# Delta rule: the next tile's feature products ahead of the group's transpose and first lane steps in VectorE's order

**Profiler page.** How to read it: one execution, slowest core, us unless ns; L and a number is a source line. 1 busy time by engine, 2 the same in 40 slices (tenths; PEclk the granted TensorE clock), 3 DMA queues, 4 the chain that set the end, 5 groups by cost and what they waited for, 6 DMA issues and landing times.

```text
span 692.2 us, 10367 instructions
## 1 busy us (share of the span) xinstructions
PE 493.6 (71%) x3856; PEld 372.0 (54%) x3856; DVE 428.0 (62%) x1007; ACT 268.3 (39%) x659; POOL 87.9 (13%) x118
## 2 busy tenths in 40 slices
PE   4963553489488678687776568865745499789996
PEld 2542442349122568564444356654644487469996
DVE  0468565786599665623378967986588624433465
ACT  0138502355544241257775645643400022323530
POOL 0010021020000001103333202311300001010002
PEclk9998555599699897967886778867855559799999
DMA  8991000000000000000000000000110006000000
GB/s 315 439 284 26 0 0 1 1 0 1 1 1 0 1 1 1 0 1 2 1 1 1 1 2 1 2 2 0 60 63 0 1 0 243 1 1 1 1 1 35
DMA packets 5009, 25.94 MB, mean 37 GB/s; under 512 B 736, under 2 KB 3040, under 8 KB 4192
## 3 DMA queue, kind: packets, MB, share of 16 engines
q1 hardware_dynamic: 4960, 25.29, 10.2%
HBM read 24.70 MB, written 0.59 MB: 37 GB/s over the span
## 4 chain that ended last, share of the span: by engine, by line
PE 44%; DVE 27%; ACT 13%; issue 12%; POOL 1%; DMA 1%; DVEq 1%; ACTq 0%; POOLq 0%; SPq 0%
PE ps L637 9%; ACT junk L1033 6%; PE ps L546 4%; PE ps L833 4%; PE ps L336 4%; PE ps L656 3%; PE ps L532 3%; DVE lower L1618 3%; DVE k L1616 2%; PE ps L569 2%; DVE regA L1507 2%; PE ps L845 2%; PE ps L671 2%; DVE regA L1541 2%; PE ps L737 2%
## 5 line engine op out<-in xcount | busy, mean ns | idle before, releaser
L671 PE MATMUL ps<-regW 128*32 128x64 f32 x1152 | 37.5, 256 | 42.0 <-issue 23.8
L1182 POOL TENSOR_TENSOR rstd<-rstd,mhalf 128x1 f32<-128x1 f32 x36 | 20.4, 568 | 329.7 <-DVE rstd L1480 329.7
L671 PEld LDWEIGHTS ps<-regW 128*32 128x32 f32 x1152 | 24.7, 126 | 65.7 <-issue 36.0
L1026 ACT ACTIVATE regW<-ps 128x512 f32<-128x512 f32 x72 | 42.1, 599 | 45.3 <-PE ps L656 45.0
L1033 ACT ACTIVATE junk<-regA 128x256 bf16<-128x256 f32 x144 | 58.1, 419 | 0.0
L656 PE MATMUL ps<-cst,regA 128*128 128x128 f32 x288 | 57.6, 342 | 0.0
L1559 DVE SCALAR_TENSOR_TENSOR regA<-ps,regW 128x1024 f32<-128x1024 f32 x36 | 41.8, 1218 | 25.4 <-ACT regW L1013 25.2
L656 PEld LDWEIGHTS ps<-cst,regA 128*128 128x128 f32 x288 | 39.4, 171 | 7.1 <-issue 3.1
L637 PE MATMUL ps<-rk,ball 128*128 128x65 f32 x144 | 26.7, 362 | 19.6 <-DVE rk L1636 19.6
L1541 DVE COPY_PREDICATED regA<-masks,ps 128x768 f32<-128x768 uint8 x45 | 40.5, 1034 | 0.2 <-DVE ball L1528 0.2
L569 PE MATMUL ps<-ball,regW 128*128 x256 | 33.7, 297 | 9.0 <-DVE ball L1545 6.0
(11 more groups left out here) (277 smaller groups left out, 1008.5 us busy)
## 6 DMA issues: line engine op xcount, KB each, us to landing
regW<-in_w SPq DMA_DIRECT2D x3, 2048.0 KB, 7.7
regW<-in_wd SPq DMA_DIRECT2D x1, 4096.0 KB, 20.9
regW<-in_wu SPq DMA_DIRECT2D x1, 4096.0 KB, 26.6
regA<-in_patches SPq DMA_DIRECT2D x2, 1296.0 KB, 10.3
regA<-in_tab SPq DMA_DIRECT2D x2, 1024.0 KB, 17.9
cst<-in_consts SPq DMA_DIRECT2D x1, 989.5 KB, 9.9
regA<-in_patches SPq DMA_DIRECT2D x1, 972.0 KB, 15.1
qkvw<-in_qkvw SPq DMA_DIRECT2D x1, 772.0 KB, 27.5
```

What stands on the lines that cost most here:

```text
L671: last = nc.tensor.matmul(dst, featT[:, h, v, t], both[:, :, t], start=(v == 0), stop=(v == 1))
L1026: nc.scalar.activation(featT[:, h, :, :], ps[:, o:o + 512].rearrange("p (v f) -> p v f", v=2), ACT.Copy).then_inc(S["ft_done"], 1)
```

**Old kernel.**

| what | value |
|---|---|
| profiled execution, time / span | 693.95 us / 692.2 us |
| granted TensorE clock, mean | 0.785 of full speed |
| PE busy | 493.6 us (71%) |
| DVE busy | 428.0 us (62%) |
| ACT busy | 268.3 us (39%) |
| chain that ended last: PE, DVE, ACT, issue | 44%, 27%, 13%, 12% |
| L1559 products, x36: busy; idle before | 41.8 us; 25.4 us, of it 25.2 us for the relu of L1013 |
| L1616 and L1618 row steps, x90 each: busy | 33.4 us and 36.8 us |
| L637 outputs matmuls on `rk`, x144: idle before, for the deltas of L1636 | 19.6 us |
| L1609 transpose to lanes, x3 | 1.97 us each (median) |

**Task.**

```python
q, k = dpfp(q), dpfp(k)            # relu(x), relu(-x), times itself rolled by 1 and 2, over its sum
def step(W, inp):
    qt, kt, vt, bt = inp
    v_old = einsum('bhd,bhde->bhe', kt, W)
    delta = bt * (vt - v_old)
    W = W + einsum('bhd,bhe->bhde', kt, delta)
    out = einsum('bhd,bhde->bhe', qt, W)
    return W, out
_, out = scan(step, W0, (q, k, v, beta))
out = SCALE * out / (denominator + EPS)
x = layernorm(h + out @ W_o.T)
```

**Modification.** In VectorE's loop `products(j + 1)` moves from behind the transpose to lanes and the pass's first part of row steps to ahead of them. No instruction is added, removed or altered. The order differs in passes 3, 4, 6 and 7 alone; in the other passes there is nothing to exchange.

```diff
@@ -1668,12 +1668,12 @@
                 b = j - LAG
                 if 1 <= j <= NT:
                     decayed_gram(j - 1)
+                if j + 1 < NT:
+                    products(j + 1)
                 if j in ends:
                     to_lanes(ends[j])
                 if j in STEPS:
                     solve_rows(*STEPS[j][0])
-                if j + 1 < NT:
-                    products(j + 1)
                 if 0 <= b < NT:
                     delta_of(b)
                 if b >= 1:
```

**Outcome.** New time over old: 1.0117, so slower.

The changed kernel took 703.13 us (median of 4 runs, 699.85 to 704.68); the kernel before took 695.74 us (median of 4 runs, 693.00 to 697.60). The ratio is 1.0117, with a 95% interval of 1.0085 to 1.0149: the change makes the kernel 7.4 us slower (5.9 to 10.4 us by the interval). The prediction of 707.0 us, 10.2 us above the before of then, had the direction and the mechanism. Its step of 10.2 us is 2.8 us above the measured 7.4 us, though still inside the interval.

The account below looks back on a forecast made before the run. VectorE was taken to set the pace where the change acts, TensorE waiting behind it. Net costs of 3.8 (pass 3), 5.2 (pass 6) and 1.3 us (pass 7), 10.3 us, on 696.8 us gave 707.0 us, range 702 to 711 us.

Parts of the forecast that it names:

- Main cause: Passes 3, 6 and 7: VectorE stands still until ScalarE's last relu ends, holes of 5.7, 5.6 and 1.3 us.
- Where it costs: Passes 3, 6 and 7 pay 3.8, 5.2 and 1.3 us; pass 4 loses nothing, its relu done at 373.7.
- What comes back: VectorE's later waits, for feature sums in pass 3, shrink: 1.94 us back in pass 3, 0.47 us in pass 6.
- Earlier products gain nothing: Products finish 1.75 (pass 3), 0.9 (pass 6), up to 6.8 us (pass 7) earlier; TensorE's next grams wait for VectorE anyway.
- The forecast's way to the other side: Next tile's features, not row steps, set the pace: 9.4 us off, about 687.4 us; faster by over 0.5%: 0.03.
- The size: Whole kernel: slower by 3.8 + 5.2 + 1.3 = 10.3 us; slower by over 0.5%: 0.90.
- The terms of passes 3 and 7: VectorE's hole in pass 3, 5.7 us less 1.94, costs 3.8 us; in pass 7 the hole costs 1.3 us.
- that of pass 6: VectorE's hole of 5.6 us less 0.47 us; 5.2 us reach TensorE's outputs, since the deltas come after both blocks.

**Why the prediction was right, and where it was too high.**

**Main cause: right.** The prediction was that the change, which puts the next tile's products ahead of the transpose to lanes and the row steps, makes VectorE stand still for ScalarE's last relu. It does. The row steps and the transpose to lanes, which wait for nothing but VectorE itself, filled that time before; now they queue behind products that can't start. In passes 3 to 7 VectorE's wait for the relu went from nothing to 5.18 + 5.77 + 2.48 = 13.4 us. With the relu made early in both orders, the kernel took 686.55 us with the row steps first and 687.13 us with the products first: 0.6 us apart, not 7.4. The products' 4.6 us go ahead of the row steps there too, so that the row steps start later isn't the cost by itself; the wait is. Of it 4.25 us were left with the early relu, against 4.0 us of stretched row steps that went.

**Where it costs: right.** Products first in passes 3 and 6 alone took 701.77 us against 695.33 us before; products first in passes 4 and 7 alone took 693.70 us. Pass 4 has no hole, as predicted: the gram is read at 376.10, long after the relu's end at 370.66 + 1.03 = 371.69.

**What comes back: right.** The prediction took off the later waits that the new ones would cover. In passes 3 and 6 the waits for the feature sums, 1.94 and 0.47 us, are gone; a new one of 0.36 us came in pass 4. The reciprocal of the sums (L1590) now runs without a gap (365.71 and 442.46).

**Earlier products gain nothing: right.** In pass 4 they started at 376.44, right behind the gram read at 376.10; before, they started 6.3 us after it (375.32 to 381.63), behind 6.0 us of row steps. The pass took 27.61 us against 27.54. TensorE's next gram and solve wait for what VectorE does later. The forecast's way to the other side, 687.4 us because the next tile's features set the pace, did not come.

**The size: too high, 10.3 us predicted and 7.4 us measured.** The interval of the measurement, 5.9 to 10.4 us, doesn't exclude the predicted size; the passes of the traces do, and show where it was too high. A hole is VectorE's idle time ahead of the products; all figures are us:

| pass | hole in VectorE predicted | less later wait | net predicted | hole measured | pass grew by |
|---|---|---|---|---|---|
| 3 | 5.7 | 1.94 | 3.8 | 5.18 | 1.91 |
| 6 | 5.6 | 0.47 | 5.2 | 5.77 | 5.42 |
| 7 | 1.3 | 0 | 1.3 | 2.48 | 0.42 |

The terms of passes 3 and 7 were too large, that of pass 6 was right within 0.3 us, in part by luck, since what it left out nearly cancels there. What they left out is that some row steps of the kernel before were themselves stretched: in pass 3 one took 1.38 us for 0.20, in pass 6 one 0.49 for 0.20, in pass 7 one 2.54 for 0.41. With a wait ahead of them, all three were gone after. That gives back 1.18 + 0.29 + 2.13 = 3.6 us; a fourth, 0.62 us for 0.34 later in pass 6, was gone too. Against that stand new waits for TensorE, of 0.80 us in pass 6 and 0.12 us in pass 5, and the 0.36 us of pass 4. In all VectorE was idle 12.2 us more and busy 4.2 us less in passes 3 to 7, which makes their 7.9 us.

Pass 7's hole went the other way: 2.48 us against 1.3 predicted. With products first in passes 4 and 7 alone, and pass 6 as before, it was 1.30 us. So the forecast holds behind an undisturbed pass 6, and the rest came with the change there.

That run shows the stretch by itself too: pass 7 got a hole of 1.30 us and still became 0.71 us shorter (31.62 against 32.33 us).

In-order issue is what makes the move matter at all. In pass 6 of the changed kernel VectorE had read the gram, which is all that the transpose and the row steps need, by 423.62; the transpose started at 433.93, behind products that waited until 429.40. The Trainium skill says the same in "Perfetto Trace Analysis", in the part "Per-instruction lifecycle": VectorE, ScalarE and GpSimd are "strict FIFO", while TensorE may pull weight loads ahead. For VectorE the trace agrees: nothing ran in the 5.77 us of that wait.

**What to carry to other kernels.**

An engine that takes its instructions in order should do work that is ready ahead of work that waits for another engine. Before moving an instruction up, look for when its operand arrives: here the last relu ended 5.6 to 5.7 us (in the trace of before) after the point to which the products were moved, in the two passes that paid. If the early position is wanted, move the producer first. Making the queries, keys and relus early was worth 8.8 us (686.55 against 695.33 us, most of it in passes that the exchange doesn't touch), and the order of VectorE hardly mattered any more. And price a new wait as its length, less the later waits and less the stretched instructions that it will cover.

**What the runs showed of the hardware that I had not expected.**

**Some row steps are stretched, and some of the stretches vanish behind a wait.** The second row step of pass 7 takes 2.54 us before, 2.54 us with products first in 3 and 6 alone and 2.51 us with the early relu and the old order, but 0.41 us in each kernel that has the products and their wait ahead of it in that pass. Waits don't always do it: later in pass 3 three steps take 0.65, 1.09 and 2.43 to 2.45 us in all kernels, with a wait of 1.94 us that ended 1 us ahead of them (before) and without one (after). Before, a load of instructions falls in the same moment as the stretch of pass 7. Rate of all DMA in 40 slices of 0.5 us, first of the kernel before from 440 us, in which the stretched step ran from 447.76 to 450.30:

```profile
GB/s 0 0 0 0 0 0 0 0 0 0 0 0 0 0 0 0 0 33 0 0 0 0 0 0 0 0 0 0 0 0 0 0 16 0 0 0 0 0 0 0
...
q8 instruction: 1, 0.02, 0.4%
q14 instruction: 1, 0.01, 0.1%
```

Then of the changed kernel from 446 us, in which VectorE waited for the relu from 453.79 to 456.27:

```profile
GB/s 0 0 0 0 0 0 0 0 0 0 0 0 0 0 0 0 0 33 0 0 0 0 0 0 0 0 0 0 0 0 0 0 0 0 0 16 0 0 0 0
...
q8 instruction: 1, 0.02, 0.4%
q14 instruction: 1, 0.01, 0.2%
```

The first load comes at 448.5 to 449.0 us, inside the stretched step, and after at 454.5 to 455.0 us, inside the wait. That the load causes the stretch is my reading and isn't shown: no run took the load away, and nothing in the view says which engine it serves. Three things speak against it as the whole cause. Before, a row step of 2.45 us at 369.33 has no load beside it (the nearest comes at 366.5 to 367.0 us). With the early relu and the old order the load comes at 442.5 to 443.0 us, when the stretched step (440.07 to 442.58) is about to end. And where products went first in passes 4 and 7 alone, the load fell at 449.5 to 450.0 us, just behind the wait and during the products, and stretched nothing. The Trainium skill, "Runtime: NRT & Kernel Launch", in its part on instruction fetch mechanics, calls the cost of crossing from one block of instructions to the next "mostly hidden". If that is what is seen here, it is hidden after and costs 2.1 us before; these runs can't tell.

**The length of the hole follows TensorE's clock.** The relu of pass 6 waits for the queries and keys. Windows around these matmuls (length, then busy time and instructions of PE, PEld, DVE, ACT and POOL, granted clock, DMA), after and then in the run with products first in passes 3 and 6:

```profile
424.40:427.20 2.80, 2.80 (x5) 0.99 (x4) 0.00 (x0) 0.60 (x1) 1.70 (x1) 0.63 0.00 0
```

```profile
427.10:428.90 1.80, 1.80 (x6) 0.58 (x4) 0.00 (x0) 0.85 (x2) 1.80 (x1) 1.00 0.04 9
```

At a granted clock of 1.00 (the level of 2.4 GHz) throughout the four matmuls took 1.88 us, and at a mean of 0.63, partly at the level of 1.2 GHz, 2.92 us. The eight matmuls just ahead of them (L656) took 1.38 and 1.97 us. In both kernels a wait of TensorE for VectorE (1.92 and 1.91 us) had ended 5.2 and 5.7 us before the four matmuls, and one of 0.31 us for ScalarE lay between; what made the clock differ stays open. It isn't the change: in the kernel before, too, the four took 2.85 us. The two differences, 0.59 and 1.04 us, make up the 1.58 us by which VectorE's hole was shorter: 4.19 us in the one and 5.77 us in the other. That is why pass 6 took 28.60 us in the one and 30.17 us in the other, with the same order of VectorE in that pass.
